# Moving the softplus and split instructions of a state-space mixer between three engines' queues

### What is the reference?

```python
h = tok(x)                                        # (64, 37, 256)
h = layernorm(h + mixer(h))
h = layernorm(h + experts(h))

# mixer: D_INNER 512, D_STATE 16, D_CONV 4
x_d, z = split(h @ W_in.T)
x_d = silu(causal_conv(x_d, conv_w) + conv_b)
dt_raw, B_mat, C_mat = split(x_d @ W_x.T)         # 1, 16 and 16 columns
delta = softplus(dt_raw * W_dt + b_dt)
A = -exp(A_log)
# step t, for each channel d and state s
hs = exp(delta[t] * A) * hs + delta[t] * B_mat[t] * x_d[t]
y[t] = sum_s(hs * C_mat[t]) + D_param * x_d[t]
out = (y * silu(z)) @ W_out.T

# experts: 32 of hidden width 128 in 8 groups, the 8 best of the 4 best groups, and a shared one
```

### Which lines change?

Five moves, no instruction added or removed, and one wait added. On POOL the product waits for the larger sum's semaphore as well (`soft_sum`) and stands in step 14, behind the drive of state 15 and its scatter. On DVE split 1 goes between the scans and the read of step 12, the minimum between those of step 13. On ACT split 1 goes ahead of the exponential; the router's weights go from step 11 to step 12, behind the tanh; B's copy for state 15 goes from the head of step 13 into step 12, behind the table load, and the logarithm ahead of the series. On PE the first half of chunk 3 goes from step 6 to step 7, behind `route` and `shared_gate_up`.

```diff
             def multiply_series(n):
                 pool.wait_ge(series_done, n + 1)
+                pool.wait_ge(soft_sum, n + 1)
                 nc.gpsimd.tensor_tensor(cut(small, n), cut(small, n), cut(series, n), ALU.mult).then_inc(product_done, 1)
...
-                    if i + 1 < TILES and s == 13:
+                    if i + 1 < TILES and s == 14:
                         multiply_series(i + 1)
...
-                if front and s in (6, 8):
-                    convolve(n, 3, (s - 6) // 2)
+                if front and s in (7, 8):
+                    convolve(n, 3, s - 7)
...
                 if front and s == 11:
+                    split(n, 1)
                     softplus_exp(n)
-                    split(n, 1)
-                if back and s == 11:
-                    weights(t)
                 if mix and s in (12, 14):
                     tanh_gate(i, (s - 12) // 2)
+                if back and s == (12 if front else 11):
+                    weights(t)
                 if front and s == 12:
                     nc.scalar.preload_act_table_set("natural_log_exp_and_others")
+                    if mix:
+                        copy_b(STATES * i + s + 3)
+                    softplus_ln(n)
                     softplus_series(n)
-                    softplus_ln(n)
...
-                    if pooled_next and s in B_FIRST and not (s == 11 and i + 1 < TILES):
+                    if pooled_next and s in B_FIRST and not (s in (11, 13) and i + 1 < TILES):
                         copy_b(g + 2)
...
-                if front and s in (11, 12):
-                    split(n, s - 11)
-                if front and s == 12:
-                    softplus_small(n)
+                if front and s == 11:
+                    split(n, 0)
...
                         scan(g, 0)
                         scan(g, 1)
+                    if i + 1 < TILES and s == 12:
+                        split(i + 1, 1)
+                    if i + 1 < TILES and s == 13:
+                        softplus_small(i + 1)
                     if 0 <= g + 1 < STATES * TILES and not by_pool(g + 1):
                         drives(g + 1)
```

### What does the profiler show before the change?

The page is one execution under the profiler, slowest core; times in us unless marked ns, Lnnn a source line. Parts: engine busy times, 40 slices in busy tenths (PEclk is TensorE's granted clock), DMA queues, the critical chain, the costliest instruction groups (busy, mean ns, idle before and its releaser), DMA issues.

```text
span 1168.6 us, 16964 instructions
## 1 busy us (share of the span) xinstructions
PE 995.2 (85%) x4739; PEld 757.7 (65%) x4739; DVE 958.2 (82%) x1813; ACT 671.4 (57%) x1780; POOL 792.6 (68%) x840
## 2 busy tenths in 40 slices
PE   6798889888798988989879797667599999999991
PEld 5686666666566665766656675334388888888780
DVE  4589999999999999999999999897344577777674
ACT  3575655656557574565745656443156666666661
POOL 1245468868788787887878878687700677677775
PEclk8999999999999999999999999789599999999996
DMA  5699300201112020110201001029565798889883
GB/s 181 215 326 326 91 23 23 60 14 57 33 35 68 14 60 33 48 50 18 80 10 51 25 23 53 14 61 410 185 186 172 226 274 270 258 264 283 256 258 109
DMA packets 104475, 150.28 MB, mean 129 GB/s; under 512 B 13983, under 2 KB 91231, under 8 KB 103999
## 3 DMA queue, kind: packets, MB, share of 16 engines
q1 hardware_dynamic: 87487, 107.39, 28.6%
q0 software_dynamic: 16896, 41.80, 12.4%
HBM read 72.32 MB, written 76.82 MB: 128 GB/s over the span
## 4 chain that ended last, share of the span: by engine, by line
PE 47%; DVE 22%; issue 15%; ACT 8%; POOL 3%; DMA 3%; SPq 1%; DVEq 0%; POOLq 0%; ACTq 0%
PE BC L982 11%; PE Y L826 10%; DVE arena L1368 10%; PE F L747 5%; PE Y L976 3%; PE K L844 3%; PE K L996 3%; PE F L996 3%; DMA mixer_own<-pool_dram 2%; DVE arena L1380 2%; PE F L733 2%; PE D L988 1%; ACT arena L1038 1%; PE BC L808 1%; PE K L789 1%
## 5 line engine op out<-in xcount | busy, mean ns | idle before, releaser
L1368 DVE TENSOR_TENSOR_SCAN arena<-D,arena 128x444 f32<-128x444 f32 (+1 forms) x352 | 351.1, 1037 | 12.6 <-ACT D L1087 10.4
L826 PE MATMUL Y<-arena,ident 128*128 128x444 f32 (+1 forms) x704 | 308.4, 566 | 1.6 <-DVE arena L1380 1.6
L684 POOL DMA_INDIRECT gat<-y_dram,slot_all x176 | 175.6, 998 | 126.0 <-issue 105.5
L629 POOL TENSOR_TENSOR arena<-mixer_own,arena 128x888 f32<-128x888 f32 (+1 forms) x90 | 164.9, 1833 | 69.4 <-ACT arena L1075 64.8
L617 POOL DMA_INDIRECT pool_dram<-hrow,slot_of x176 | 175.7, 998 | 45.9 <-issue 38.6
L1087 ACT ACTIVATE D<-mixer_own,aneg 128x216 f32<-128x216 f32 (+1 forms) x384 | 148.2, 427 | 94.5 <-DVE arena L1368 91.8
L629 POOL TENSOR_TENSOR arena<-arena 128x888 f32<-128x888 f32 x75 | 143.6, 1915 | 69.1 <-ACT arena L1075 67.3
L1380 DVE TENSOR_TENSOR arena<-arena,BC 128x888 f32<-128x888 f32 (+1 forms) x176 | 184.9, 1050 | 5.7
L982 PE MATMUL BC<-arena,xt 128*128 x716 | 186.1, 383 | 0.0
L826 PEld LDWEIGHTS Y<-arena,ident 128*128 128x128 f32 x704 | 129.3, 203 | 75.2 <-issue 70.1
L1087 ACT ACTIVATE D<-arena,aneg 128x216 f32<-128x216 f32 x320 | 127.0, 437 | 83.0 <-DVE arena L1368 83.0
(11 more groups left out here) (230 smaller groups left out, 1590.6 us busy)
## 6 DMA issues: line engine op xcount, KB each, us to landing
mixer_own<-pool_dram SPq DMA_DIRECT2D x179, 144.0 KB, 3.7
y_dram<-mixer_own SPq DMA_DIRECT2D x179, 128.0 KB
pool_dram<-filler SPq DMA_DIRECT2D x5, 4176.0 KB, 31.8
arena<-in_experts_dram SPq DMA_DIRECT2D x1, 7680.0 KB, 23.3
arena<-in_x_dram SPq DMA_DIRECT2D x10, 648.0 KB, 4.2
pool_dram<-filler SPq DMA_DIRECT2D x1, 4896.0 KB, 35.6
arena<-in_experts_dram SPq DMA_DIRECT2D x1, 4608.0 KB, 15.9
pool_dram<-hrow,slot_of POOLq DMA_INDIRECT x176, 2.7
```

The source lines that it names most:

```text
L629: nc.gpsimd.tensor_tensor(cut(drive[g % DRIVES], i), cut(du[i % 2], i), b_row[pooled(g) % B_ROWS][:, None, 0:width(i)].broadcast_to([P, KI ...
L684: nc.gpsimd.indirect_dma_start(out=gat[0:r, k, b, :], out_offset=None, in_=y_rows[0:(blocks_by(t) - k) * P, :], in_offset=bass.IndirectOff ...
L826: mm = nc.tensor.matmul(Y[j][:, 0:w], ident[:], read[g % 3][:, j * w:(j + 1) * w], start=(s == 0), stop=(s == STATES - 1), skip_group_chec ...
L1368: nc.vector.tensor_tensor_scan(state[g % 2][:, lo:hi], D[b][:, 0:hi - lo], drive[g % DRIVES][:, lo:hi], 0.0, ALU.mult, ALU.add).then_inc(s ...
```

### What were the times without the change?

| what | value |
|---|---|
| median of three runs | 1176.44 us (1171.94 to 1177.12) |
| profiled execution | 1170.4 us, span of its instructions 1168.6 us |
| mean granted TensorE clock in it | 0.945 of full speed |
| busy share of the span | PE 85%, DVE 82%, POOL 68%, PE weight load 65%, ACT 57% |
| instructions | 16964 |

### Did it help?

The edit saved 3.1% of the run time.

The changed kernel takes 1139.12 us (median of four runs, 1134.51 to 1140.22) where the kernel before took 1174.51 us (four runs, three of them those that the forecast had); the ratio is 0.9691, interval 0.9653 to 0.9729. That is faster, as forecast, and 2 us under the lower end of the range. The profiled execution took 1138.67 us around a span of 1136.8 us, 31.8 us less than that of before.

A forecast was written before the change was run, and what follows sets the result against it. GpSimd's order, not VectorE's full queue, was taken to set the tiles' end. Eight tiles at 3.1 us, one at 2 and the first at half a microsecond made 27 us: 1176.44 - 27 = 1149 us, range 1141 to 1167.

The forecast's parts named there:

- The drive's 0.6 us at the router: Route and shared gate ahead of chunk 3: the next copy of B, and GpSimd's drive behind it, start 0.6 us earlier.
- the rest of DVE's 1.24: VectorE's 1.24 us of idle time at L1422 go; only 0.6 arrive, the rest is waited for behind GpSimd at L1482.
- its race: Step 12: the split, 0.38 us long, begins some 0.5 us before GpSimd's drive can, gaining 1.69 us per tile.
- the 0.4: Minimum between scan and read of step 13: meeting short GpSimd instructions could cost it 0 to 0.4 us.
- the 1.2 forecast: GpSimd's drive at the split: 1.2 us earlier, 0.6 from the router and 0.6 from its wait for B vanishing.
- The 0.2 us taken off for the product: Product behind the larger sum: hidden with only 0.2 us to spare, so the tile's 3.3 us were cut to 3.1.
- the last line of the sum: Whole kernel: 27 us taken from the runs' median of 1176.44, giving 1149; from the profiled 1170.4 it gave 1143.4.
- TensorE's clock: Rival: shorter tiles put falls to 1.2 GHz into the chain to B's copy, up to 1.6 us per tile, 1163; chance 0.08.
- The lost race: Rival: the drive beats the split in every tile, 0.5 us per tile lost, 1153 us; chance 0.15.
- The late product: Rival: longer scatter or series leaves the last sum waiting for the product; tiles gain only 1.1 us, 1167; chance 0.10.
- The copy that waits for PE: Rival: ScalarE stands at the last B's copy behind slow TensorE, delaying decays some 4 us per tile, 1210; chance 0.05.
- The rule against it: Port exclusion, first starter holding: the larger sum would end behind the product only, gain 1.4 us there, 1163 us.

The follow-up runs named there:

- the split alone: Kernel before with only the split's third part moved between scans and read of step 12, ScalarE's part ahead of its exponential: 1168.26 us, ratio 0.9991.
- its removal from the whole: Changed kernel with VectorE's split and minimum put back behind the read of step 12: 1141.40 us, ratio 0.9762 to the kernel before.
- the product alone: Kernel before with only GpSimd's series product moved behind the larger sum, in step 14, with its wait: 1163.14 us, ratio 0.9938.
- the two later series: Changed kernel measured again, unaltered, beside the kernel before: 1140.51 against 1172.23 us, and 1139.97 against 1171.85 us.
- router alone: Kernel before with only TensorE's route and shared gate moved ahead of half of chunk 3: 1165.87 us, ratio 0.9974.
- copy back: Changed kernel with the last drive's B copied at the head of step 13 again, behind logarithm and series: 1149.57 us, ratio 0.9838 to the kernel before.
- scatter earlier: Changed kernel with one GpSimd scatter moved from step 12 to step 3: 1142.98 us, ratio 0.9751 to the kernel before.

### Why was the prediction right, and where it was wrong?

**Right: the mechanism.** Each tile with scatters was to gain 3.1 us, and six of the eight gained 3.13. The drive's 0.6 us at the router came, and the rest of DVE's 1.24 was held again as said, though at L1463 and not at L1482 first. The split won its race; the minimum met no drive (0.60 us, so none of the 0.4); the sum ended 0.95 us behind the last drive; the product was hidden by 0.23 us. That POOL's order and not DVE's queue sets the end is shown by the split alone (ratio 0.9991), by its removal from the whole (0.1 to 0.2 us a tile) and by the product alone (1.65 us a tile where no clock falls).

That the 3.1 came out so closely is in part luck. Taken from the tile's first scan (at 310.16 us before, at 298.62 after), the drive that held the split begins 0.91 us earlier and not the 1.2 forecast, for its wait for B fell from 0.62 to 0.19 us and not to nothing; so the last drive ends 3.05 us earlier and not 3.3. The 0.2 us taken off for the product, which stayed hidden, made up for that.

**Wrong: the last line of the sum, "against the median 1176.44 - 27 = 1149".** The forecast carried the 6 us between the profiled execution and the median of three runs over to the changed kernel. In the later series before has medians of 1170.4 to 1172.2 us, which is where its profiled execution lay (1170.4), and the changed kernel's profiled execution (1138.67) lies within 0.5 us of its median (in the two later series 3.0 below it and 0.8 above). So no run shows this term in the changed kernel, and it makes 6.0 of the 9.9 us by which 1149 was off. The same sum against the profiled execution gives 1143.4, inside the range that was named and 4.3 us above what was measured.

**Wrong: TensorE's clock, entered only as a rival that loses.** The forecast read the earlier trace rows as falls that lie where PE has time. That holds for six tiles; in the two others the fall costs 1.56 us each, near the 1.6 that the forecast named as a price to be paid afterwards, and it names neither these tiles of 72.8 us nor their cause. With the change the falls that cost are gone: 3.1 us in the profiled executions. The forecast's own range reached 8 us down, for held time, and had nothing for this term.

**Small terms of the sum that were put too low:** the tile without scatters brought 2.75 and not 2 us, the first 0.64 and not 0.5, the front 0.37 and not 0. With the clock's 3.1, 8 x 0.03 and the 0.3 us that the sum rounded off this makes, within 0.1, the 4.8 us by which 31.8 exceeds 27.

**The rivals.** The lost race was tried at its worst and costs 0.1 to 0.2 us a tile, not 0.5. The late product is real where the copy of B is late (1.20 us of DVE's time). The copy that waits for PE did not come: no scan waits behind a late copy of B in the timeline above, where DVE goes from the larger sum to the last one without idle time.

**The rule against it.** By the Trainium skill, "SBUF — State Buffer", section "Who interferes with whom", the larger sum would have ended behind the product only. The trace of before has it held by two GpSimd instructions in turn (3.29 us); the product's removal alone shortened the tile by 1.65 us, more than the 1.4 us that the rule left for the whole place. By the Trainium skill, in the same section, a VectorE instruction with at most one SBUF input does not contend with GpSimd unless it runs in a mode that takes both ports: the split with one operand from PSUM agrees (0.38 us beside a drive). The Trainium skill names copies and tensor-scalar instructions there among those that can enter such a mode and contend: the minimum at 2.02 and 1.90 us and the copy of 111x8 at 0.95 us agree.

### What carries over to other kernels?

Where two engines hold each other up, look for the one whose queue sets the end: a held instruction counts as busy, and freeing it where that queue is unchanged only moves the hold (ratio 0.9991), while moving one instruction of that queue behind the critical one shortened every tile that the clock left alone, by 1.65 us. Before summing gains by tiles, list the length of each tile: two that differ by 1.6 us tell of a cost that lies beside the change and that the change can give back or take. Hold a sum made in a profiled execution against that execution, and treat a median of three runs as a draw with its own spread.

### What was not expected of the hardware?

- In the rows shown the granted clock is 0.50 behind idle stretches of PE of 2.26 to 2.88 us; whether that costs next to nothing or 1.6 to 1.7 us of a tile hangs on where in the tile it falls. In four kernels (product alone, router alone, copy back, scatter earlier) long tiles took back part or all of what the short ones gained.
- A copy of 111x8 numbers on VectorE was held until the end of a drive like a large instruction: 0.95 in place of 0.22 us.
- A held VectorE instruction was passed by GpSimd's next one in eight tiles even where that one's operand came 0.15 us or more after VectorE was ready (366.80 against 366.65 us), and in another kernel it was not passed with the operand 0.17 us ahead (359.33 against 359.50). No rule found here covers both.
